# A four-layer graph network: the edge MLP's first layer moved into layer 1, and layer 3's tensor product laid out anew

### What is the reference?

```python
h = jnp.maximum(_layernorm(x, axis=-1), 0.0)
x = x + segment_sum(h[src] * edge_weight[:, None], dst)           # layer 1
...
h = jnp.maximum(_layernorm(x, axis=-1), 0.0)                      # layer 3, MUL = 8
hid = jax.nn.relu(edge_feat @ W1 + b1)                            # (e, 32) @ (32, 64): needs no node
w = (hid @ W2 + b2).reshape(e, 4, MUL, MUL)                       # (e, 64) @ (64, 256)
w_000, w_011, w_101, w_110 = (w[:, 0], w[:, 1], w[:, 2], w[:, 3])
s, v = h[:, :MUL], h[:, MUL:].reshape(n, MUL, 3)
s_e, v_e = s[src], v[src]
sh0, sh1 = edge_sh[:, 0], edge_sh[:, 1:4]
m0 = ALPHA * (einsum('ei,eio->eo', s_e * sh0[:, None], w_000) + C110 * einsum('eim,em,eio->eo', v_e, sh1, w_110))
m1 = ALPHA * (einsum('ei,em,eio->eom', s_e, sh1, w_011) + einsum('eim,eio->eom', v_e * sh0[:, None, None], w_101))
x = x + segment_sum(m0 and m1) + self-interaction
```

### Which lines change?

The hidden layer `relu(ef @ W1 + b1)` of all edges is computed in layer 1, in halves of a block, and stored to DRAM (64 x 212,992 floats); layer 3 loads it, 64 x 6656 floats for a block. In layer 3 GpSimd only gathers; VectorE makes the factors, with the edge's spherical components copied to PSUM by ScalarE. W2's columns are ordered anew, so that for each edge and output the four paths lie beside each other; a group then takes two multiplications and one sum in place of five and two, and the sum of a group is issued after the multiplications of the next. The row buffer is given free once the factors are made, no longer at a block's end. Several stages share semaphores, with other counts to wait for and the same order of work.

```diff
+            def features_load(b, s):                       # SyncE, layer 1
+                for n in range(2):
...
+                        sp.wait_ge(HID["done"][n], b * NH)
+                        sp.dma_start(l1_ef[n], rows).then_inc(HID["ef_loaded"][n], 16)
...
+            pe.wait_ge(S["w_loaded"], 16 * 11)
+            with pe.Fori(0, NB) as b:
+                for n in range(2 * NH):
+                    q, (m, k) = n % 2, divmod(n, NH)
+                    cols = slice(k * HSTEP, min(HALF, (k + 1) * HSTEP))
+                    if k == 0:
+                        pe.wait_ge(HID["ef_loaded"][m], b * 16 + 16)
+                    pe.wait_ge(HID["taken"][q], b * NH + n // 2)
+                    pe.matmul(hid_ps[q][:, 0:cols.stop - cols.start], w_mlp1[0:F, 0:MLP], l1_ef[m][:, cols],
+                              start=True, stop=True).then_inc(HID["done"][q], 1)
...
+            def hidden_block(b):                           # ScalarE, layer 1
+                for n in range(2 * NH):
...
+                    act.activation(l1_h[m][:, cols], hid_ps[q][:, 0:cols.stop - cols.start], ACT.Relu,
+                                   bias=w_mlp1[0:MLP, MLP:MLP + 1]).then_inc(HID["taken"][q], 1)
+                    if k == NH - 1:
...
+                        act.dma_start(hidden_dram[:, bass.ds(b * (T * P) + m * HALF, HALF)], l1_h[m])\
+                           .then_inc(HID["stored"][m], 16)
...
-            with pool.Fori(0, NPAIR) as i:
-                for s in range(2):
-                    gather_block(3, L3, l3_rows, l3_idx, i, s)
-                    products(i, s)
+            gather_blocks(3, L3, l3_rows, l3_idx)
...
+            def stage_rows(i, s):                          # ScalarE, layer 3
+                act.wait_ge(L3["combined"], 2 * i + s)
+                act.wait_ge(L3["edge_loaded"][s], i * 16 + 16)
+                act.activation(l3_sh_ps[s], l3_sh[s], ACT.Copy).then_inc(L3["staged"][s], 1)
+                act.wait_ge(L3["gathered"][s], i * (16 * T) + 16 * T)
+                act.activation(l3_factors[s][:, :, 2 * MUL:3 * MUL], l3_rows[s][:, :, 0:MUL], ACT.Copy)\
+                   .then_inc(L3["staged"][s], 1)
...
+            def reduce_group(s, n, i):
+                g, q = n % NG, n % 2
+                v.wait_ge(L3["w_taken"][q], i * NG + n // 2 + 1)
+                v.tensor_reduce(l3_red[:, g * GT * MUL:(g + 1) * GT * MUL, :].rearrange("p n k -> p (n k)"),
+                                l3_prods[q].rearrange("p n (k i) -> p (n k) i", i=MUL), AX.X, ALU.add)\
+                 .then_inc(L3["reduced"], 1)
...
-                v.wait_ge(L3["products_ready"][s], i + 1)
-                run(v.tensor_reduce(l3_scal[s][:, :, MUL:2 * MUL], l3_dot[s], AX.X, ALU.add))
+                run(v.tensor_tensor(l3_dot, rows[:, :, MUL:F].rearrange("p t (i m) -> p t i m", m=3),
+                                    bc(sh[:, :, 1:4], [P, T, MUL, 3], 2), ALU.mult))
+                v.tensor_tensor(factors[:, :, 0:MUL], rows[:, :, 0:MUL], sh[:, :, 0:1].to_broadcast([P, T, MUL]), ALU.mult)
+                v.wait_ge(L3["staged"][s], i * 2 + 2)
+                v.tensor_tensor(l3_vec, rows[:, :, MUL:F].rearrange("p t (i m) -> p t m i", m=3),
+                                sh[:, :, 0:1].unsqueeze(3).to_broadcast([P, T, 3, MUL]), ALU.mult)\
+                 .then_inc(L3["rows_free"], 1)
+                run(v.tensor_reduce(factors[:, :, MUL:2 * MUL], l3_dot, AX.X, ALU.add))
...
-                    v.tensor_tensor(l3_p0.rearrange("p t (o i) -> p t o i", i=2 * MUL),
-                                    w[:, :, 0:2 * MM].rearrange("p t (o i) -> p t o i", i=2 * MUL),
-                                    bc(l3_scal[s][:, cols, :], [P, GT, MUL, 2 * MUL], 2), ALU.mult)
-                    v.tensor_tensor(l3_p1[:, 0, :].rearrange("p (t o i) -> p t o i", o=MUL, i=MUL), path(2),
-                                    bc(rows[:, cols, 0:MUL], [P, GT, MUL, MUL], 2), ALU.mult)
-                    for m in range(3):
-                        ins = v.tensor_tensor(l3_p1[:, 1 + m, :].rearrange("p (t o i) -> p t o i", o=MUL, i=MUL), path(3),
-                                              bc(l3_vec[s][:, cols, m::3], [P, GT, MUL, MUL], 2), ALU.mult)
-                    ins.then_inc(L3["w_taken"][q], 1)
+                    v.tensor_tensor(prods[:, :, :, 0:3 * MUL],
+                                    w[:, :, 0:3 * MUL].rearrange("p (t o) k -> p t o k", o=MUL),
+                                    bc(factors[:, cols, :], [P, GT, MUL, 3 * MUL], 2), ALU.mult)
+                    v.tensor_tensor(prods[:, :, :, 3 * MUL:6 * MUL],
+                                    w[:, :, 3 * MUL:4 * MUL].unsqueeze(2).to_broadcast([P, GT * MUL, 3, MUL]),
+                                    bc(vec[:, cols, :], [P, GT, MUL, 3 * MUL], 2), ALU.mult).then_inc(L3["w_taken"][q], 1)
+                    if g:
+                        reduce_group(s, n - 1, i)
...
-                    v.tensor_reduce(l3_msg[s][:, cols, 0:MUL], l3_p0.rearrange("p t (o i) -> p t o i", i=2 * MUL),
-                                    AX.X, ALU.add)
-                    run(v.tensor_reduce(l3_red[:, :, cols, :].rearrange("p k t o -> p k (t o)"),
-                                        l3_p1.rearrange("p k (n i) -> p k n i", i=MUL), AX.X, ALU.add))
...
-                for m in range(3):
-                    ins = v.tensor_tensor(vec[:, :, :, m], l3_red[:, 0, :, :],
-                                          sh[:, :, 1 + m:2 + m].to_broadcast([P, T, MUL]), ALU.mult)
-                run(ins)
-                for m in range(3):
-                    ins = v.tensor_tensor(vec[:, :, :, m], vec[:, :, :, m], l3_red[:, 1 + m, :, :], ALU.add)
-                ins.then_inc(L3["rows_free"], 1)
+                v.tensor_tensor(l3_msg[s][:, :, 0:MUL], red[:, :, :, 0], red[:, :, :, 1], ALU.add)
+                run(v.tensor_tensor(l3_turned, red[:, :, :, 2:3].to_broadcast([P, T, MUL, 3]),
+                                    bc(sh[:, :, 1:4], [P, T, MUL, 3], 2), ALU.mult))
+                v.tensor_tensor(l3_msg[s][:, :, MUL:F].rearrange("p t (o m) -> p t o m", m=3),
+                                l3_turned, red[:, :, :, 3:6], ALU.add)\
+                 .then_inc(L3["combined"], 1)
...
+                for n in range(2 * NG):                    # TensorE, layer 3: no W1 matmuls
...
+                        pe.wait_ge(L3["h_loaded"][s], i * 16 + 16)
                     pe.wait_ge(L3["w_taken"][q], turn)
                     for t in range(GT):
...
+                        last = pe.matmul(flat(bank[2 + q])[:, t * WN:(t + 1) * WN], l3_h[s][:, at_t:at_t + P],
                                          w_mlp2[:, :], start=True, stop=True)
                     last.then_inc(L3["w_done"][q], 1)
```

More of the change, by code:

```diff
@@ L45 @@
 NG = T // GT
+HALF = T * P // 2
+HSTEP = 512
+NH = -(-HALF // HSTEP)
 SCANS = 3
@@ L113, in build @@
         by_rank_ef = dram("sorted_ef_t", (F, C * P))
+        hidden_dram = dram("mlp_hidden", (MLP, C * P))
         cursors = dram("cursors", (NP, 1), I32)
@@ L217, in build @@
         l1_zero = take(ZCH)
+        l1_ef = [take(HALF)[0:F, :] for _ in range(2)]
+        l1_h = [take(HALF)[0:MLP, :] for _ in range(2)]
         at[0] = 0
@@ L252, in build @@
         at[0] = 0
-        l3_scal = [take(T * 2 * MUL, T, 2 * MUL) for _ in range(2)]
-        assert at[0] <= at_free
-        at[0] = at_free
+        l3_factors = [take(T * 3 * MUL, T, 3 * MUL) for _ in range(2)]
+        at[0] = max(at[0], at_free)
         l3_idx = [take(T, dt=I32) for _ in range(2)]
@@ L258, in build @@
         l3_sh = [take(T * 4, T, 4) for _ in range(2)]
[L259 to L265, removed]
+        l3_h = [take(T * P)[0:MLP + 1, :] for _ in range(2)]
+        l3_prods = [take(GT * MUL * 6 * MUL, GT * MUL, 6 * MUL) for _ in range(2)]
+        l3_vec = take(T * 3 * MUL, T, 3, MUL)
+        l3_dot = take(T * 3 * MUL, T, MUL, 3)
+        l3_turned = take(T * 3 * MUL, T, MUL, 3)
+        l3_red = take(T * MUL * 6, T * MUL, 6)
         l3_msg = [take(T * F, T, F) for _ in range(2)]
@@ L282, in build @@
         cont_ps = half(0, C)
+        l3_sh_ps = [half(1 + 2 * s, 4 * T).rearrange("p (t k) -> p t k", k=4) for s in range(2)]
+        hid_ps = [half(5 + 2 * s, 512)[0:MLP, :] for s in range(2)]
         l1_w_ps = [half(4 + 2 * s, T) for s in range(2)]
@@ L308, in build @@
         Z_LOADED = [sem(f"l2_z_loaded{r}") for r in range(ZRING)]
-        L3 = layer_sems(3, "ones_ready carry_ready", "edge_loaded mlp_loaded products_ready h_done h_taken w_done w_taken")
+        L3 = layer_sems(3, "ones_ready carry_ready reduced combined",
+                        "edge_loaded h_loaded staged w_done w_taken")
+        HID = {m: [sem(f"hidden_{m}{s}") for s in range(2)] for m in "ef_loaded done taken stored".split()}
         LIN = {m: [sem(f"linear_{m}{s}") for s in range(2)] for m in "staged transposed t_ready done taken".split()}
@@ L455, in edge_blocks @@
```

(93 more changed lines are left out.)

130 lines of the change are left out of this document (67 added, 63 removed).

### What did one profiled run look like?

One profiled execution on the slowest core, in us unless ns is written; L12 is line 12 of the kernel. 1 busy time (PEld: TensorE's weight loads), 2 busy tenths in 40 slices (PEclk: granted clock), 3 DMA queues, 4 the chain that ended last, 5 costly groups with the idle time before them and its releaser, 6 DMA issues. The chain is left out here.

```text
span 10362.5 us, 43185 instructions
## 1 busy us (share of the span) xinstructions
PE 2671.9 (26%) x6744; PEld 1462.6 (14%) x6744; DVE 5367.5 (52%) x10192; ACT 881.3 (9%) x981; POOL 7524.3 (73%) x7615
## 2 busy tenths in 40 slices
PE   3300000000000000010000000000049999999993
PEld 2200000000000000010000000000034444444441
DVE  9705111122111111122666666679928888888894
ACT  0000000000000000000111111104421111111110
POOL 6777777767777777777777777747757777777774
PEclk9999999999999999985555555555555555555555
DMA  1442111112111111112333333323311111111111
GB/s 32 14 15 57 28 28 28 28 28 52 53 53 53 53 53 53 53 39 71 106 106 106 106 106 106 106 79 140 145 33 29 33 40 33 36 36 33 39 33 24
DMA packets 383727, 587.16 MB, mean 57 GB/s; under 512 B 223463, under 2 KB 316643, under 8 KB 361848
## 3 DMA queue, kind: packets, MB, share of 16 engines
q0 software_dynamic: 232160, 148.47, 10.3%
q1 hardware_dynamic: 91624, 353.83, 9.8%
q10 hardware_dynamic: 59824, 83.85, 3.3%
HBM read 348.50 MB, written 237.17 MB: 57 GB/s over the span
## 5 line engine op out<-in xcount | busy, mean ns | idle before, releaser
L544 POOL DMA_INDIRECT arena<-tab,arena x4992 | 4730.1, 948 | 1518.1 <-issue 1512.9
L544 POOL DMA_INDIRECT arena<-tab_src,arena x1664 | 1572.5, 945 | 502.2 <-issue 502.2
L931 PE MATMUL psum<-w_mlp,arena 65*128 65x256 f32 x3328 | 1566.5, 653 | 113.6 <-DVE arena L1415 113.6
L931 PEld LDWEIGHTS psum<-w_mlp,arena 65*128 65x128 f32 x3328 | 1052.7, 331 | 985.4 <-issue 733.0
L1207 DVE TENSOR_TENSOR arena<-arena,psum 128x1664 f32<-128x1664 f32 x32 | 60.4, 1888 | 1794.4 <-DMA arena<-tab,arena 1794.4
L920 PE MATMUL psum<-arena,w_mlp 32*64 32x512 f32 x832 | 813.0, 1082 | 1.0 <-DVE x_sb L1004 1.0
L868 PE MATMUL psum<-arena,from_left 128*128 128x32 f32 x6 | 1.9, 412 | 2831.7 <-DVE arena L978 2236.3
L1237 DVE TENSOR_TENSOR_SCAN arena<-psum,arena 128x52 f32<-128x52 f32 x2048 | 447.3, 300 | 370.1 <-DMA arena<-fill 370.1
L898 PE MATMUL psum<-diag,ones 128*128 128x128 f32 x8 | 2.1, 441 | 2239.3 <-DVE diag L1278 2239.3
L1140 DVE TENSOR_TENSOR arena<-arena 128x52 f32 x32 | 8.1, 252 | 1047.4 <-DMA arena<-tab,arena 1044.5
L1415 DVE TENSOR_TENSOR arena<-psum,arena 128x256 f32<-128x256 f32 x1248 | 535.9, 482 | 0.0
(11 more groups left out here) (232 smaller groups left out, 5307.6 us busy)
## 6 DMA issues: line engine op xcount, KB each, us to landing
arena<-tab,arena POOLq DMA_INDIRECT x4992, 2.4
sums<-arena SPq DMA_DIRECT2D x96, 832.0 KB, 3.9
fill<-arena ACTq DMA_DIRECT2D x32, 1664.0 KB, 5.8
arena<-in_edge_attr SPq DMA_DIRECT2D x32, 1664.0 KB
arena<-fill SPq DMA_DIRECT2D x32, 1664.0 KB, 7.9
message_logits<-arena SPq DMA_DIRECT2D x32, 1664.0 KB, 11.7
arena<-message_logits SPq DMA_DIRECT2D x32, 1664.0 KB, 7.6
sums<-arena ACTq DMA_DIRECT2D x32, 884.0 KB, 3.7
```

The lines of the kernel that those rows point to most:

```text
L544: pool.indirect_dma_start(out=to, out_offset=None, in_=table, in_offset=bass.IndirectOffsetOnAxis(ap=idx, axis=0)).then_inc(done, 16)
L931: last = pe.matmul(flat(bank[2 + q])[:, t * WN:(t + 1) * WN], l3_h[q][:, t * P:(t + 1) * P], w_mlp2[:, :], start=True, stop=True)
```

### How fast was the old version?

| what | value |
|---|---|
| median time | 10365.5 us (10365.24 to 10368.24) |
| profiled execution | 10364.36 us, its span 10362.5 us |
| busy over the span | PE 26%, DVE 52%, ACT 9%, POOL 73% |
| granted TensorE clock | 0.9 or more of full to about 4900 us, then 0.5 |
| indirect gathers of layers 0, 1 and 3 (page) | 4992, mean 948 ns, idle before them 1518.1 us in sum |
| indirect gathers of layer 2 (page) | 1664, mean 945 ns, idle before them 502.2 us in sum |
| traffic in the slices with layer 2's gathers | 106 GB/s |
| chain that ended last, by line | PE L931 12%, PE L920 6%, DVE L1343 2%, POOL L544 2%, DVE L1428 1% |
| layer 3's first group of W2 matmuls | starts at 7785.73 us; the chain repeats every 75 to 79 us from there |
| L1421, VectorE's other sum in a group | 128x32 from 128x512, mean 663 ns |
| one scan of layer 3 (L1390) | 0.25 us in the timeline |

### Faster or slower?

The edit saved 3.1% of the run time.

The kernel after takes 10050.8 us (median of 4 executions, 10044.3 to 10051.9) against 10366.9 us before (10365.2 to 10368.3). The ratio is 0.9694, with a 95% interval of 0.9677 to 0.9711: 316 us less. The profiled spans are 10362.5 us before and 10042.5 us after, 320 us apart, and the two traces place all of it.

The account below looks back on a forecast made before the run. GpSimd's gathers were the floor, 65.4 us a block in layer 3, with VectorE at about 67; blocks of 66 to 69 against 76 us save 280 us, less 0 to 20 us for layer 1: 10095 us, range 10030 to 10190.

Parts of the forecast that it names:

- the forecast block of 66 to 69 us: Layer 3: a block takes 66 to 69 us against 76, so 32 x 8.8 = 280 us less.
- TensorE drops out as the limit: Layer 3: W2 matmuls alone are about 49 us of a 76 us block, so GpSimd or VectorE takes over.
- The floor of GpSimd, 65.4 us a block from layer 1: Layer 3: GpSimd only gathers, at layer 1's pace of 26 blocks in 1700 us, 65.4 us a block.
- VectorE at "about 67 us": Layer 3 block: 13 groups of 3.7 us make 48, plus scans, factors, closing operations and waits: about 67 us.
- The waits within a block: Layer 3, VectorE: waits in a row add 1.5 to 2 us to a block.
- Layer 1 as a free place: Layer 1: idle TensorE and ScalarE take the hidden layer; traffic rises from 53 to about 92 GB/s, costing 0 to 20 us.
- The strongest way to a slower end: Loads and stores delay layer 1's gathers, VectorE's new operations run at 1.9 us per 416 elements: block above 77, kernel about 10420 us.
- The shared semaphores cost nothing: Stages sharing semaphores: claimed to add no time.

### Why was the prediction right?

The prediction was 10095 us, in a range of 10030 to 10190, and the kernel took 10050.8 us. The direction and the stage were right, TensorE did drop out, and the forecast block of 66 to 69 us holds the measured 66.6. But the gain of 270 us was 46 us too small, and the engine named for the new pace was the wrong one: the block was added up as VectorE's 67 us, VectorE takes 61.1, and GpSimd's gathers happen to lie at 66.6. That so near a block time came out of it is luck.

**The main cause.** Layer 3's 32 blocks went from 76.2 to 66.6 us each, 296 of the 320 us between the profiled spans. Before, TensorE was the limit: 5.61 us a group of four edges per partition, 3.78 us of it W2 and the rest W1, so 72.9 us for 13 groups; in the other 3.3 us it waited for VectorE, nearly all at the loop's return. After, GpSimd's 52 gathers are, which the change cannot shorten. That these gathers are the limit was shown by taking away 8 of them in each block: the pace fell to 61.1 us, the kernel to 9872.6 us, and VectorE was busy 985 of 1000 us.

**Neither half does it alone.** With only the hidden layer moved to layer 1, the kernel took 10245.0 us, 107 us less than before: GpSimd's gathers, with the products for the edge factors that it still made, then took 72.75 us a block, and VectorE waited for them in all 32 blocks. With only the new tensor product, and the hidden layer left in layer 3, it took 10340.8 us, 11 us less: TensorE kept its 5.61 us a group. Together they give 316 us and not 118. With the hidden layer moved and the factors on VectorE, but the old five multiplications and two sums per group, it took 10157.0 us at 69.9 us a block. So in this order each part uncovers the next engine's limit: TensorE 76.2, GpSimd with products 72.75, VectorE with old groups 69.9, GpSimd's gathers 66.6. Of other orders only the one that leaves the hidden layer for last was run, and there it is worth all but 11 us.

**"TensorE drops out as the limit": right.** Its W2 matmuls waited 270 of 1000 us after the change, 254 of them for VectorE.

**The floor of GpSimd, 65.4 us a block from layer 1: right within 1.2 us.** It was read from 26 blocks in 1700 us; the stretch holds 26.15, so layer 1's pace is 65.0 us. The other 1.6 us are mostly slower gathers: 969 ns on average in layer 3 after, against 949 before and 944 in layer 1; 52 x 0.025 = 1.3 us.

**VectorE at "about 67 us": wrong, it is 61.1 us.** This is the step that failed. Each instruction's duration was well taken: 0.97 us was expected for a multiplication of 768 elements and 0.94 us measured, 1.75 us for the sum of 1536 and 1.74 us measured. The error was to add them. Here is one group of the kernel after (start, length, engine, line), and the first instruction of the next:

```profile
9001.87 0.93 DVE L1463 TENSOR_TENSOR arena<-psum,arena 128x768 f32<-128x768 f32 x1
9002.72 0.94 DVE L1466 TENSOR_TENSOR arena<-psum,arena 128x768 f32<-128x768 f32 x1
9003.59 1.74 DVE L1436 TENSOR_REDUCE arena<-arena 128x192 f32<-128x1536 f32 x1
9005.25 0.75 DVE L1425 TENSOR_TENSOR_SCAN arena<-cont,arena 128x52 f32<-128x52 f32 x3
9005.92 0.93 DVE L1463 TENSOR_TENSOR arena<-psum,arena 128x768 f32<-128x768 f32 x1
```

One instruction starts some 0.08 us before the one in front of it ends (0.93 us long, 0.85 us from start to start), so a group with three scans takes 4.05 us and not the 3.7 + 0.76 = 4.5 us of the sum. That is 0.4 us in 11 groups and, with the two that have no scans, nearly 5 us a block. The waits within a block, taken as 1.5 to 2 us, are about 0.6 to 0.9 us. With 61 us for VectorE the sum would have gone by GpSimd's 65.4 us, 10.8 us a block less, and come to about 10030 us, the lower end of the range; with the slower gathers it was 9.5 us less, where 8.8 had been said. The two errors partly cancelled.

**Where the missing 46 us lie.** The forecast gain was 280 us in the blocks less about 10 us kept for layer 1. The pace gave 295.6 us (16 more), the 10 us were not needed, and the two ends of layer 3, below, gave 24 us; the medians lie 4 us less apart than the profiled spans.

**Layer 1 as a free place: right.** The gathers there took 945 ns before and 944 after, at 53 and 93 GB/s (92 had been worked out). I had kept up to 20 us for it; it cost nothing: from the first gather of layer 1 to GpSimd's first read of its sums it takes 2094.3 us (2431.8 to 4526.1), against 2096.2 us before and 2094.2 us in the kernel with only the new tensor product, whose layer 1 has nothing to add.

**The two ends of layer 3 were left out.** VectorE's work in the first block starts 14.2 us earlier. Of that, 5.8 us lie behind the first gather of layer 3 (71.9 us before, 66.1 us after), where GpSimd's three products stood (5.7 us). The other 8.4 us are there already at that gather (7710.0 and 7701.6 us). They are small differences all along layers 0 to 2, which the kernel with only the new tensor product shows too (7699.0 us), so they are not an effect of the hidden layer in layer 1; what makes them stays open. The end comes 10.2 us sooner, since the last block's work, which nothing covers, is shorter.

**The strongest way to a slower end, in which VectorE's new operations run at the slow rate of the old closing multiplications, did not come.** The new operations on 1248 elements take 1.45 to 1.82 us, where the rate of the old closing multiplications (1.92 us for 416) would have made 5.8 us. Those were slow because of their neighbour: 1.92 us beside GpSimd's products, and 0.69 us in the kernel with the hidden layer alone moved, where they run while GpSimd is still gathering. The Trainium skill ("SBUF — State Buffer", section "SBUF: two separate sides") says that a VectorE operation with both inputs in SBUF and a GpSimd operation that reads SBUF lock each other out; the trace agrees, with these two numbers.

**"The shared semaphores cost nothing": in line with the traces**, since before layer 3 nothing grew; no run took them alone.

### What carries over to other kernels?

When several engines are within some per cent of each other, write down each one's time per block with its hand-overs, in order; a change is worth the distance to the next one in that list, and its parts cannot be judged singly (the two halves gave 107 and 11 us alone, 316 us together). Work that needs no earlier result belongs in a stage where its engines stand idle behind another one, here GpSimd's gathers. For an engine near the limit take the time from start to start in the timeline and not the sum of durations, which was nearly 5 us too high in 61.

### What was not expected?

**A loop's return cost VectorE 3.2 us in the kernel before.** Every second block, at the top of the loop, VectorE sat idle with nothing to wait for (three blocks in a row in the timeline of before, the first and the third at a return):

```profile
8621.54 1.45 DVE L1401 TENSOR_REDUCE arena<-arena 128x416 f32<-128x1248 f32 x1 [3.24 <-issue]
8694.66 1.45 DVE L1401 TENSOR_REDUCE arena<-arena 128x416 f32<-128x1248 f32 x1
8774.02 1.45 DVE L1401 TENSOR_REDUCE arena<-arena 128x416 f32<-128x1248 f32 x1 [3.34 <-issue]
```

TensorE, the limit there, pays for it. Its wait for VectorE at the change of blocks is 6.1 to 6.7 us at every return from 8000 to 10,050 us, and 0.5 to 1.1 us at the other change; blocks took 79 and 73 us in turn. One such place:

```profile
8625.49 3.75 PE L931 MATMUL psum<-w_mlp,arena 65*128 65x256 f32 x8 [6.40 <-DVE arena L1415]
```

Not all of it is the gap: in the kernel with only the new tensor product, which has none, TensorE waits 4.2 and 2.1 us in turn. In the kernel with 44 gathers, where VectorE sets the pace, VectorE's wait at that place is 0.60 and 0.25 us in turn. The queue that carries instructions shows the same split (whole execution; before, then after):

```profile
q14 instruction: 115, 0.94, 0.0%
```

```profile
q14 instruction: 45, 0.37, 0.0%
```

From 8600 to 9600 us this queue moved 33 packets before, 34 with the hidden layer alone moved and 36 with the old groups, and none in the other four kernels. The three kernels with seven VectorE instructions a group have 115 to 117 packets in all, and two of them show the gap; in the third VectorE waits 7.3 us at that place for GpSimd's products, which hides it. The four with three instructions a group have 44 to 46 packets and no gap. That a longer loop body is fetched anew on each turn is the likely reading, worth 1.6 us a block where VectorE is the limit, but no run changed the length of the loop alone. The Trainium skill ("Runtime: NRT & Kernel Launch", section "Instruction fetch mechanics") says that a taken branch whose target is not in the two pages of instructions at hand must wait for that page to be fetched; the gaps and the packets, which come together, agree with it.

**The gathers of layer 3 take 969 ns after and 945 ns with the factors on VectorE but the old groups**, with the same loads of hidden rows (53 and 52 GB/s). So it is not that traffic that slows them. Single gathers of 1.03 and 1.24 us come in step with VectorE's groups, but which operation does it stays open; it is worth about 1.3 us of each block's 66.6.
